# Routing of an expert layer, tile by tile inside the gather that feeds it

**Profile.** How to read it: one execution, slowest core, us unless ns; L and a number is a source line. 1 busy time by engine, 2 the same in 40 slices (tenths; PEclk the granted TensorE clock), 3 DMA queues, 4 the chain that set the end, 5 groups by cost and what they waited for, 6 DMA issues and landing times. The chain is left out here.

```text
span 4493.1 us, 64320 instructions
## 1 busy us (share of the span) xinstructions
PE 3700.8 (82%) x19849; PEld 2830.6 (63%) x19850; DVE 1837.3 (41%) x5512; ACT 887.5 (20%) x2492; POOL 1631.3 (36%) x1753
## 2 busy tenths in 40 slices
PE   3999999988878888865999865656667778999996
PEld 1444454457777777754666644555555557999996
DVE  3444420024334443444222283233344554444687
ACT  0333323310000000023111170000000002444453
POOL 1000000047777777733000036777777770000000
PEclk9999999978787777755999986788888899999998
DMA  4333333333333333332122054344455554433333
GB/s 156 121 120 123 125 116 149 147 117 111 110 110 111 111 111 110 111 122 90 62 82 80 28 158 133 107 126 136 148 152 161 174 183 156 148 111 115 108 108 107
DMA packets 213227, 545.38 MB, mean 121 GB/s; under 512 B 42897, under 2 KB 111358, under 8 KB 198119
## 3 DMA queue, kind: packets, MB, share of 16 engines
q1 hardware_dynamic: 121816, 297.98, 19.7%
q0 software_dynamic: 83344, 235.38, 17.8%
q10 hardware_dynamic: 7808, 8.92, 0.6%
HBM read 363.19 MB, written 178.51 MB: 121 GB/s over the span
## 5 line engine op out<-in xcount | busy, mean ns | idle before, releaser
L731 POOL DMA_INDIRECT a_msg<-scratch_hrel,k_rel_row x784 | 749.7, 956 | 1078.8 <-issue 1072.4
L1519 POOL DMA_INDIRECT b_msg<-scratch_gtab,k_src_row x784 | 763.2, 973 | 269.3 <-issue 263.5
L1568 PE MATMUL b_ps<-b_hit,b_msg 128*128 128x128 f32 x3136 | 492.6, 323 | 304.6 <-DMA b_msg<-scratch_gtab,k_src_row 296.4
L665 PE MATMUL r_psm<-k_w,r_xnT 128*128 128x512 f32 x1568 | 741.6, 609 | 0.9 <-ACT r_xnT L608 0.9
L834 PE MATMUL a_ps<-a_hit,a_msg 128*128 128x128 f32 x3136 | 562.9, 354 | 184.1 <-DMA a_msg<-scratch_hrel,k_rel_row 176.5
L1568 PEld LDWEIGHTS b_ps<-b_hit,b_msg 128*128 128x128 f32 x3136 | 460.9, 233 | 367.2 <-issue 299.6
L834 PEld LDWEIGHTS a_ps<-a_hit,a_msg 128*128 128x128 f32 x3136 | 522.2, 260 | 218.2 <-DVE a_hit L773 141.4
L1946 PE MATMUL l_psg<-k_hall,k_whhT 128*128 128x128 f32 x4672 | 565.8, 279 | 5.7 <-DVE k_hall L2063 5.5
L1946 PEld LDWEIGHTS l_psg<-k_hall,k_whhT 128*128 128x128 f32 x4672 | 542.9, 192 | 13.5 <-DVE k_hall L2063 5.9
L665 PEld LDWEIGHTS r_psm<-k_w,r_xnT 128*128 128x128 f32 x1568 | 278.0, 191 | 273.8 <-issue 251.8
L617 ACT COPY r_hst<-r_psm 128x512 f32<-128x512 f32 x392 | 229.6, 586 | 517.7 <-PE r_psm L665 517.5
(11 more groups left out here) (255 smaller groups left out, 3769.9 us busy)
## 6 DMA issues: line engine op xcount, KB each, us to landing
scratch_hrel<-r_hst SPq DMA_DIRECT2D x98, 1024.0 KB
l_xr<-scratch_xrow SPq DMA_DIRECT2D x146, 512.0 KB, 3.6
scratch_xrow<-n_xs SPq DMA_DIRECT2D x50, 512.0 KB, 3.2
a_msg<-scratch_hrel,k_rel_row POOLq DMA_INDIRECT x784, 2.8
b_msg<-scratch_gtab,k_src_row POOLq DMA_INDIRECT x784, 2.8
scratch_buf<-k_zpad POOLq DMA_DIRECT2D x8, 1024.0 KB, 6.6
scratch_ybuf<-x_ys POOLq DMA_DIRECT2D x8, 1024.0 KB
x_xr<-scratch_buf SPq DMA_DIRECT2D x7, 1024.0 KB, 15.1
```

The lines of the kernel that those rows point to most:

```text
L665: mm = pe.matmul(psm[:, c % 4], xnT[:, u, kk], k.w[:, kk, c * 512:(c + 1) * 512], start=(kk == 0), stop=(kk == 1))
L731: pool.indirect_dma_start(msg[:, q, j], None, table, bass.IndirectOffsetOnAxis(ap=rows[:, g, j:j + 1].bitcast(U32), axis=0)).then_inc(s_m[ ...
L1519: pool.indirect_dma_start(msg[:, q, j], None, k.gtab, bass.IndirectOffsetOnAxis(ap=k.src_row[:, g, j:j + 1].bitcast(U32), axis=0)).then_in ...
L1568: mm = pe.matmul(ps[:, u, kk, 0:WIN], msg[:, g % SL, j, kk * P:(kk + 1) * P], hit[:, u, j], start=(j == 0), stop=(j == PER - 1))
```

**Starting point.**

| What | us |
|---|---|
| time, median of 3 runs | 4495.27 |
| the profiled execution: time | 4494.84 |
| the profiled execution: span, first to last instruction | 4493.1 |
| first gather: first GpSimd issue | at 949.07 |
| first gather: start of its last issue | at 1936.37 |
| routing: first DMA issue | at 1945.89 |
| experts: first DMA issue | at 2114.34 |
| TensorE busy in the whole span | 3700.8 (82%) |
| GpSimd busy in the whole span | 1631.3 (36%) |
| DVE busy in the whole span | 1837.3 (41%) |

**Computes.**

```python
# L0_gnn: the first graph layer
deg = jnp.maximum(jnp.zeros((R, N)).at[edge_type, dst].add(1.0), 1.0)
h_all = jnp.einsum('nd,rdo->rno', x, W_r)
msg = h_all[edge_type, src] / deg[edge_type, dst][:, None]
agg = jax.ops.segment_sum(msg, dst, num_segments=N)
return agg + x @ W0_w.T + W0_b
...
# L0_ffn: the expert layer
probs = jax.nn.softmax(x @ gate_w + gate_b, axis=-1)
idx = jnp.argmax(probs, axis=-1)
one_hot = jax.nn.one_hot(idx, E)
pos = (jnp.cumsum(one_hot, axis=0) * one_hot).sum(-1).astype(jnp.int32) - 1
buf = jnp.zeros((E, C, D)).at[idx, pos_safe].set(x, mode='drop')
hmid = jax.nn.relu(jnp.einsum('ecd,edf->ecf', buf, w1) + b1[:, None, :])
ybuf = jnp.einsum('ecf,efd->ecd', hmid, w2) + b2[:, None, :]
...
x = x + _L0_gnn_ref(_layernorm(x), ..., edge_index, edge_type_16, 6250)
x = x + _L0_ffn_ref(_layernorm(x)[None], ...)[0]
x = x + _L1_gnn_ref(_layernorm(x), ...)
x = x + _L1_ffn_ref(_layernorm(x)[None], ...)[0]
```

**Modification.**

`stage_gather` and `stage_route` become one stage, `stage_first`. All loops over groups are written out. In slot g of each engine's program stand the steps of group g and, where a tile has become complete some slots before, a step of that tile: transposed sums in the slot in which it starts, the row sums and the square root one slot later, scaling two, transposing three, logits four slots later. Tiles are routed in seven batches (five of 8, one of 6, one of 3) instead of four; of a batch, the logits' step comes 5, the choice 6, the slots 7 and the scatters 10 slots after its last tile. The normalised rows lie in a ring of 16 tiles instead of 49. The weights of the first two experts are loaded at the start of the experts' stage, from ScalarE's queue, and the products wait for them.

```diff
-def stage_gather(k, name, table, rows, weighted):
...
+def stage_first(k, x, gate_w, gate_b, table, rows_of):
...
+        xn = sb("g_xn", [P, XN, D])
...
+    cuts = [a for a in range(0, NT - 8, 8)] + [NT - 3, NT]
+    batches = list(zip(cuts[:-1], cuts[1:]))
...
+        def tiles(along):
+
+            begin = [k.ready[t] if along else t for t in range(NT)]
+            for t in range(1, NT):
+                begin[t] = max(begin[t], begin[t - 1] + 1)
+            slots = range(begin[-1] + 8)
...
+                @block.gpsimd
+                def _(pool):
+                    pool.iota(tok_i[:], pattern=[[P, NT]], base=EX * k.CS, channel_multiplier=1).then_inc(S["tok"], 1)
+                    pool.wait_ge(S["tok"], 1)
+                    pool.tensor_copy(tok[:], tok_i[:]).then_inc(S["tok"], 1)
+
+                    def scatter(b):
+                        lo, hi = batches[b]
+                        hold(k, pool, S["sl"], b + 1)
+                        pool.wait_ge(S["xn"], hi)
+                        for t in range(lo, hi):
+                            if t >= SR:
+                                hold(k, pool, s_s[t % SR], 16 * (t // SR))
+                            pool.indirect_dma_start(
+                                k.buf, bass.IndirectOffsetOnAxis(ap=k.slot_write[:, t:t + 1].bitcast(U32), axis=0),
+                                xn[:, t % XN], None).then_inc(s_s[t % SR], 16)
+
+                    for g in slots:
+                        if along and g < NG:
+                            q = g % SL
+                            if g >= SL:
+                                hold(k, pool, s_mm, g - SL + 1)
+                            for j in range(PER):
+                                pool.indirect_dma_start(
+                                    msg[:, q, j], None, table,
+                                    bass.IndirectOffsetOnAxis(ap=rows_of[:, g, j:j + 1].bitcast(U32), axis=0)
+                                ).then_inc(s_m[q][j], 16)
+                        for b in ended(g - 10):
+                            scatter(b)
+                    for b in range(len(batches)):
+                        if begin[batches[b][1] - 1] + 10 not in slots:
+                            scatter(b)
+                    for q in range(SL if along else 0):
+                        for j in range(PER):
+                            pool.wait_ge(s_m[q][j], 16 * 2 * NB)
+                    for u in range(SR):
+                        pool.wait_ge(s_s[u], 16 * len(range(u, NT, SR)))
+
...
+                    def turn_sums(t):
+                        if along:
+                            pe.wait_ge(s_add, k.ready[t])
+                        if t >= 1:
+                            pe.wait_ge(S["a"], t)
+                        for kk in range(2):
+                            mm = pe.transpose(psa[:, kk * P:(kk + 1) * P], k.accT[:, kk, t * P:(t + 1) * P], k.ident[:])
+                        mm.then_inc(S["tp"], 1)
+
...
+                    pe.wait_ge(S["ld"], 32)
+                    if along:
+                        weigh(0)
+                    for g in slots:
+                        if along and g + 1 < NG:
+                            weigh(g + 1)
+                        if along and g < NG:
+                            sums(g)
+                        for t in begun(g - 4):
+                            logits(t)
+                        for b in ended(g - 6):
+                            ranks(b)
+                        for t in begun(g - 3):
+                            turn(t)
+                        for t in begun(g):
...
+                    def norm(t):
+                        act.wait_ge(S["nm"], t + 1)
+                        if t >= XN:
+                            act.wait_ge(s_s[t % SR], 16 * ((t - XN) // SR + 1))
+                            act.wait_ge(S["t2"], t - XN + 1)
+                        act.activation(halves(xn[:, t % XN]), x1(t), ACT.Identity, bias=rstd[:, t % 2, 2:3],
+                                       scale=rstd[:, t % 2, 1:2]).then_inc(S["xn"], 1)
...
+                    for g in slots:
+                        for b in ended(g - 5):
+                            powers(b)
+                        for t in begun(g - 3):
+                            turn(t)
+                        for t in begun(g - 2):
+                            norm(t)
+                        for t in begun(g - 1):
+                            root(t)
...
+                    for g in slots:
+                        if along and g + 2 < NG:
+                            hot(g + 2)
+                        if along and g + 1 < NG:
+                            build(g + 1)
+                        for b in ended(g - 7):
+                            route_slots(b)
+                        for b in ended(g - 6):
+                            route_choice(b)
+                        for b in ended(g - 5):
+                            route_logits(b)
+                        for t in begun(g - 2):
+                            scale(t)
+                        for t in begun(g - 1):
+                            rows(t)
+                        if along and g < NG:
+                            add(g)
+
+
+        for_windows(k, "a_", scan, ended=lambda: tiles(False), fixed=lambda: tiles(True), flag=k.late)
-def stage_route(k, x, gate_w, gate_b, w1, w2, b2):
...
-                for u in range(2):
-                    act.dma_start(k.w1s[:, u], w1[u].rearrange("(k p) f -> p k f", p=P)).then_inc(S["wl"], 16)
-                    act.dma_start(k.w2s[:, u], w2[u].rearrange("(f p) d -> p f d", p=P)).then_inc(S["wl"], 16)
-                    act.dma_start(k.b2s[:, u], b2[u:u + 1].rearrange("o d -> (o d)").partition_broadcast(P)).then_inc(S["wl"], 16)
...
+def stage_experts(k, w1, b1, w2, b2):
...
+        def weights(queue, e):
+            u = e % 2
+            queue.dma_start(w1s[:, u], w1[e].rearrange("(k p) f -> p k f", p=P)).then_inc(s_w[u], 16)
+            queue.dma_start(w2s[:, u], w2[e].rearrange("(f p) d -> p f d", p=P)).then_inc(s_v[u], 16)
+            queue.dma_start(b2s[:, u], b2[e:e + 1].rearrange("o d -> (o d)").partition_broadcast(P)).then_inc(s_c[u], 16)
...
-                    if e >= 2:
-                        pe.wait_ge(s_w[u], 16 * (e // 2))
+                    pe.wait_ge(s_w[u], 16 * (e // 2 + 1))
...
             @block.scalar
             def _(act):
+                weights(act, 0)
+                weights(act, 1)
                 act.wait_ge(S["bt"], 1)
...
-                    stage_gather(k, "a_", table, k.rel_row, True)
+                    stage_first(k, x, L0_ffn_gate_w, L0_ffn_gate_b, table, k.rel_row)
                     k.end_stage()
-                with ExitStack() as ffn:
-                    fs = lambda n, s: ffn.enter_context(nc.sbuf_tensor("k_" + n, s, F32))
-                    F = L0_ffn_w1.shape[2]
-                    k.w1s, k.w2s = fs("w1s", [P, 2, 2, F]), fs("w2s", [P, 2, F // P, k.D])
-                    k.b2s = fs("b2s", [P, 2, k.D])
-                    stage_route(k, x, L0_ffn_gate_w, L0_ffn_gate_b, L0_ffn_w1, L0_ffn_w2, L0_ffn_b2)
-                    k.end_stage()
-                    stage_experts(k, L0_ffn_b1, L0_ffn_w2, L0_ffn_b2, L0_ffn_w1)
-                    k.end_stage()
+                stage_experts(k, L0_ffn_w1, L0_ffn_b1, L0_ffn_w2, L0_ffn_b2)
+                k.end_stage()
                 stage_combine(k, L1_gnn_W)
                 k.end_stage()
                 stage_second(k, L1_gnn_b, L1_ffn_W_ih, L1_ffn_b_ih, L1_ffn_b_hh, L1_ffn_W_hh)
```

More of the change, by code:

```diff
@@ L697, in stage_relations @@
         for_windows(k, "deg", deg.window, ended, lambda: run(True))
-def stage_gather(k, name, table, rows, weighted):
-    nc, D, NG = k.nc, k.D, k.NG
-    SL = 7
+def stage_first(k, x, gate_w, gate_b, table, rows_of):
+    nc, D, NG, NT, EX = k.nc, k.D, k.NG, k.NT, k.EX
+    SL, XR, SR, XN = 7, 4, 8, 16
     B = 2 * SL
     NB = NG // B
+    STEPS = 3
+    ROUTE = 27 + 2 * STEPS
+    LAST = k.N - (NT - 1) * P
     assert NG % B == 0
-    s_p, s_mm, s_add, s_wt, s_th, s_t0, s_t1, s_z = (
-        k.sem(name + n) for n in ("p", "mm", "add", "wt", "th", "t0", "t1", "z"))
-    s_t = (s_t0, s_t1)
-    s_m = [[k.pool_dma_sem(f"{name}m{u}{j}") for j in range(PER)] for u in range(SL)]
-    sems = [s_p, s_mm, s_add, s_wt, s_th, s_t0, s_t1, s_z, *(s for m in s_m for s in m)]
-    with ExitStack() as st:
[L714 to L723, removed]
@@ new lines, in stage_first @@
+    cuts = [a for a in range(0, NT - 8, 8)] + [NT - 3, NT]
+    batches = list(zip(cuts[:-1], cuts[1:]))
+    NW = max(b - a for a, b in batches)
+    assert NW <= 8
+    batch_of = [i for i, (a, b) in enumerate(batches) for _ in range(a, b)]
+    s_p, s_mm, s_add, s_wt, s_th, s_t0, s_t1 = (k.sem("a_" + n) for n in ("p", "mm", "add", "wt", "th", "t0", "t1"))
+    s_t = (s_t0, s_t1)
+    s_m = [[k.pool_dma_sem(f"a_m{u}{j}") for j in range(PER)] for u in range(SL)]
```

(96 more changed lines are left out.)

415 lines of the change are left out of this document (200 added, 215 removed).

**Forecast.** It took GpSimd's indirect loads to set the first gather's pace, with routing hidden in other engines' slack. Its terms, -169 + 51 + 13 + 32 + 6 = -67 us, gave 4428 us, 8 times in 10 within 4408 to 4456.

**Outcome.** Run time went down by 1.8%.

The changed kernel took 4414.68 us (median of 4 runs, 4412.13 to 4416.77) against 4495.69 us before (4 runs by now, 4494.93 to 4498.69): 81.0 us less, a ratio of 0.9818 with a 95% interval of 0.9801 to 0.9835. The profiled execution's span fell from 4493.1 to 4414.4 us.

What follows compares the result with a forecast made beforehand.

Steps and rivals of the forecast that it cites:

- GpSimd sets the gather's pace, and the routing's 169 us go: First gather: GpSimd's 784 indirect loads pace it; the separate 169 us routing stage moves into slack of waiting engines, -169 us.
- The rival, a gather paced by DVE's and TensorE's in-order queues: First gather: those queues fall behind GpSimd, 0.6 us more per group, 118 us back, about 4533 us; slower outcome given 0.06.
- 40 scatters inside the gather, +51 us: GpSimd's queue in the first gather: about 40 of 49 scatters fall inside, 0.96 + 0.30 us each, +51 us.
- A busier DVE slows GpSimd's issues by 17 ns, +13 us: First gather: indirect load issues rise from 956 to the second gather's 973 ns beside a busier DVE, +13 us.
- A tail of 32 us after the last add: End of the merged stage: the last three tiles need the last group, leaving 32 us before the experts' first load.
- The first experts' weights come late, +6 us: Start of the experts' stage: ScalarE's six weight loads and the first weights' transfer delay the first product, +6 us.

**Why the prediction was near and where its terms were off.**

The prediction was 4428 us with 4408 to 4456 as its range; 4414.7 us was measured. The main cause of the gain is that the routing's work moved under GpSimd's loads: with the tiles put back behind the gather, and the rest of the change left in, the kernel took 4479.2 us, so the overlap alone is worth 64.5 of the 81.0 us. Another 14 us stay without any overlap (4479.2 us beside 4493.2 for the kernel before, measured together). With the stages merged, the first tile no longer waits 11.3 us behind the gather's last add for the stage's end and its first loads, the 49 tiles go 5.7 us faster, for which no cause is shown, and the end behind the last tile, with 3 scatters instead of 7, is 3.0 us shorter; 5.4 us go back at the experts' first product. The prediction had these only inside its terms, not as gains that need no overlap: the first two within the 169 us, the smaller last batch in the tail. The last 2.5 us are what the two measurements of the kernel before differ by. Moving the weights' loads alone, in the kernel before, gave 4494.1 us beside 4493.2, nothing.

- *GpSimd sets the gather's pace, and the routing's 169 us go.* Held: between the gather's last add and the experts' first load there are now 27.3 us instead of 169.0. Taking 16 of the 40 scatters out of the queue, with all tile steps left in the gather, shortened the gather by 21.0 us, 16 times a scatter's 1.28 us plus half a microsecond. Before a batch of scatters GpSimd idles the usual 0.30 us, so none waits for its tile inside the gather. The rival, a gather paced by DVE's and TensorE's in-order queues, fell with this; its 4533 us left out the 13 us for slower issues that the sum had, with which it would have been 4546. One reading in this step was wrong, without harm to it: TensorE does not mostly wait for messages in the gather. It was busy for 204 of 250 us there, and only the idle time before its sums was nearly all such waits (176.5 of 184.1 us).
- *40 scatters inside the gather, +51 us.* Held: 40 at 1.28 us are 51.2 us.
- *A busier DVE slows GpSimd's issues by 17 ns, +13 us.* This step failed, in size and in cause. The issues went from 956 to 961 ns, +4 us, and the second gather, which the change leaves alone, went from 973 to 977 ns in the same profile, so not even these 4 us can be put down to the tile steps. The second gather's 973 ns, from which the step argued, do not come from a busy DVE as such: in the kernel before, the first quarter of that gather had a less busy DVE (73 of 250 us) than any quarter of the first gather (about 100 of 250 us) and already showed 972 ns. Most of the difference goes with one DVE instruction that the second gather has and the first lacks, as the next section but one shows; that is read from one trace, sorted by what DVE ran, and no run without that instruction was made.
- *A tail of 32 us after the last add.* Mis-sized by 5 us: it measured 27.3 us, from 2001.60 to 2028.88 us. The estimate let the batch before stand in the way of the last one. It did so (the last tile's root was ready at 2007.2 us, and DVE scaled it at 2011.3, behind that batch's slots), but for 4 us only: DVE had the last batch's slots 20.3 us after the last add (at 2021.9 us), and three scatters and the stage's end took the other 7 us.
- *The first experts' weights come late, +6 us.* Nearly right in size: the first product came 4.9 us later after the first load (12.65 us against 7.79). The cause was in part another: the reason given was ScalarE's time to issue the six loads, and these did end late, at 2039.7 us; but what came last were the last rows of the experts' buffer, for which TensorE waited until 2040.2 us. Their eight loads took a median of 6.8 us to land with the weights' 4 MB beside them, and 2.6 us without. The Trainium skill says of such loads (Trainium Kernel Development and Optimization, Key Constraints) that DMAs from several engines' queues run on the same 16 DMA engines and interleave; the trace agrees, by these 6.8 against 2.6 us.

The misses of 9 us (issues), 5 us (tail) and 1 us (weights) have the same sign and make 15 us; a start 1.2 us later and 1.9 us lost after the first product go the other way, which leaves the profiled span at 78.7 us less where 67 were forecast. So the forecast was near because its large terms held, not because large errors cancelled.

**What to carry to other kernels.**

Where one queue's issues set the pace of a stage, work of other engines can go under it as long as they have idle time. What it cost inside the gather here is only what it added to that queue, item by item: 1.28 us for each scatter. What can't begin before the last load stays as a tail, here 27 us. So look for waits of that same queue and put such items there: 16 scatters moved from inside the gather to GpSimd's 17.8 us wait behind its last load gave another 22 us. A mean that is higher in another stage is evidence for a cause only if it rises with that cause within the stage. Sort the instructions by what runs beside them before taking it over as a price.

**What the runs showed of the hardware.**

An indirect DMA's issue was longer when it began inside certain DVE instructions, not whenever DVE was busy. The first quarter of the second gather, in the kernel before, shows 972 ns with DVE busy for 73 us (columns of the first line as in the page, of the second as in the windows above):

```profile
L1519 POOL DMA_INDIRECT b_msg<-scratch_gtab,k_src_row x197 | 191.5, 972 | 60.0 <-issue 58.8 <-PE b_ps L1568 1.2
```

```profile
2720.00:2970.00 250.00, 152.08 (x836) 135.91 (x836) 73.48 (x144) 1.33 (x4) 190.27 (x197) 0.75 0.40 120
```

In the second gather of the kernel before, DVE builds each group's one-hot tile with one comparison of two SBUF inputs (0.68 us). GpSimd's timeline there, and DVE's in the same stretch:

```profile
2810.26 0.95 POOL L1519 DMA_INDIRECT b_msg<-scratch_gtab,k_src_row  x1 [0.31 <-issue]
2811.51 1.10 POOL L1519 DMA_INDIRECT b_msg<-scratch_gtab,k_src_row  x1 [0.30 <-issue]
...
2816.69 1.06 POOL L1519 DMA_INDIRECT b_msg<-scratch_gtab,k_src_row  x1 [0.30 <-issue]
...
2819.32 0.96 POOL L1519 DMA_INDIRECT b_msg<-scratch_gtab,k_src_row  x1 [0.30 <-issue]
...
2877.42 1.47 POOL L1519 DMA_INDIRECT b_msg<-scratch_gtab,k_src_row  x1 [0.30 <-issue]
```

```profile
2811.11 0.68 DVE L1646 TENSOR_TENSOR b_hit<-k_iota,k_rel 128x512 f32<-128x512 f32 x1
...
2816.25 0.68 DVE L1646 TENSOR_TENSOR b_hit<-k_iota,k_rel 128x512 f32<-128x512 f32 x1
...
2819.59 0.68 DVE L1646 TENSOR_TENSOR b_hit<-k_iota,k_rel 128x512 f32<-128x512 f32 x1
...
2877.37 0.69 DVE L1646 TENSOR_TENSOR b_hit<-k_iota,k_rel 128x512 f32<-128x512 f32 x1
```

The issues at 2811.51 and 2816.69 us begin inside a comparison and take 1.10 and 1.06 us; the one at 2819.32 us begins before one and takes 0.96. The lengthening goes with what is left of the comparison: with 0.64 us left (the issue at 2877.42 us) it took 1.47 us, with 0.28 us left 1.10, and with 0.12 us or less 0.95 to 0.96. The six that began within the first 0.03 us of a comparison took 0.95. This looks like an issue that waits for the comparison's end unless it came first.

Over 780 issues of that gather read from the timeline, the 71 that begin inside a comparison average 1.12 us and the other 709 average 0.958: 71 x 0.16 = 11 us, most of the 13 us between the two gathers. It is not that comparison alone. Two tile steps of the second gather with both inputs in SBUF do the same (23 issues that begin inside the first average 1.08 us, 17 inside the second 1.03), some 4 us together; and so does the first gather's integer comparison, which has one tile as its input (68 issues at 1.015 us beside 0.952 for the other 716), which takes about as much off the difference. In the changed kernel's first gather, issues that begin inside a tile's row add (17) or its statistics (10) average 0.953 and 0.954 us, no longer than the others; the row add has one input in PSUM, the statistics have one input.

The Trainium skill (SBUF — State Buffer, Who interferes with whom) says that a DVE instruction with two SBUF inputs contends with a GpSimd instruction that reads SBUF, since its second input comes through the read interface that the two share. The trace agrees, by the 0.16 us, though the integer comparison shows that two SBUF inputs are not the only case here; that the port is the way in which it happens was not tried.

The routing as a stage of its own ran with TensorE's granted clock at 0.50, its lower level of 1.2 GHz, over all of its 169 us, in which TensorE was busy for 102 us in short pieces; the run with the tiles behind the gather showed the same, 0.51 over its 148.5 us. Inside the gather the same steps run at the gather's mixed 0.72 to 0.80.
